# Four transformer-like layers in one kernel: tail reordered around single fillers, second attention quotient ahead of a weight fold, keys split 3/2, filler moved from image 0's centring

**Profile.** How to read it: one execution, slowest core, us unless ns; L and a number is a source line. 1 busy time by engine, 2 the same in 40 slices (tenths; PEclk the granted TensorE clock), 3 DMA queues, 4 the chain that set the end, 5 groups by cost and what they waited for, 6 DMA issues and landing times.

```text
span 205.8 us, 12916 instructions; the slowest of 8 cores (203.2 to 205.8 us)
## 1 busy us (share of the span) xinstructions
PE 189.3 (92%) x5898; PEld 160.8 (78%) x5898; DVE 147.2 (72%) x613; ACT 104.3 (51%) x358; POOL 11.4 (6%) x23
## 2 busy tenths in 40 slices
PE   8989899998989999999999999999999999999694
PEld 6647478667878888988888888988888888988373
DVE  2699877667767777787777777787777777787321
ACT  2576585260555445445555445445555445445380
POOL 5350700000000000000000000000000000000000
PEclk9999999999999999999999999999999999999969
DMA  2880000000000000000000000000000000000001
GB/s 73 178 233 26 5 0 2 3 0 6 3 3 2 0 0 0 0 0 0 2 2 0 0 0 0 0 2 0 0 0 0 0 2 0 2 0 3 3 0 38
DMA packets 1489, 3.01 MB, mean 15 GB/s; under 512 B 288, under 2 KB 800, under 8 KB 1472
## 3 DMA queue, kind: packets, MB, share of 16 engines
q1 hardware_dynamic: 1360, 2.69, 5.3%
q10 hardware_dynamic: 112, 0.11, 0.2%
HBM read 2.60 MB, written 0.20 MB: 14 GB/s over the span
## 4 chain that ended last, share of the span: by engine, by line
PE 68%; ACT 12%; DVE 10%; issue 3%; DMA 3%; POOL 2%; SPq 0%; POOLq 0%; DVEq 0%
PE image L1079 24%; PE image L1060 20%; PE sums L1094 9%; ACT ry L495 4%; ACT ry L493 4%; DVE hf L836 3%; PE image L1109 2%; POOL kb L360 2%; ACT sums L501 2%; PE image L1248 1%; DMA vec<-in_vec 1%; DVE rt L810 1%; PE image L1253 1%; DMA wrow<-in_wrow 1%; ACT sums L499 1%
## 5 line engine op out<-in xcount | busy, mean ns | idle before, releaser
L1060 PE MATMUL image<-hf,band 64*64 64x64 f32 x2352 | 60.9, 221 | 7.4 <-DVE hf L836 7.1
L1060 PEld LDWEIGHTS image<-hf,band 64*64 64x64 f32 x2352 | 52.0, 134 | 12.9 <-DVE hf L836 10.4
L1079 PE MATMUL image<-nf,band 64*64 64x64 f32 x2400 | 57.7, 221 | 0.5 <-DVE nf L804 0.5
L1079 PEld LDWEIGHTS image<-nf,band 64*64 64x64 f32 x2400 | 52.1, 134 | 2.3 <-DVE nf L804 0.7
L493 ACT ACTIVATE ry<-image 128x162 f32<-128x162 f32 (+1 forms) x96 | 26.2, 273 | 40.2 <-PE image L1060 38.7
L810 DVE SCALAR_TENSOR_TENSOR rt<-image,ry 128x162 f32<-128x162 f32 (+1 forms) x96 | 27.0, 281 | 21.3 <-ACT ry L495 18.7
L1094 PE MATMUL sums<-hf,con 128*64 128x64 f32 x600 | 33.0, 234 | 0.6 <-DVE hf L829 0.5
L495 ACT ACTIVATE ry<-ry 128x162 f32<-128x162 f32 (+1 forms) x96 | 29.3, 305 | 3.1
L836 DVE SCALAR_TENSOR_TENSOR hf<-sums,hf 128x128 f32<-128x128 f32 (+1 forms) x100 | 25.2, 253 | 6.1 <-ACT sums L501 5.5
L829 DVE SCALAR_TENSOR_TENSOR hf<-image,hf 128x128 f32<-128x128 f32 (+1 forms) x100 | 25.2, 253 | 5.7 <-PE image L1079 5.7
L1094 PEld LDWEIGHTS sums<-hf,con 128*64 128x64 f32 x600 | 23.5, 136 | 7.4 <-DVE hf L829 0.9
(11 more groups left out here) (187 smaller groups left out, 159.8 us busy)
## 6 DMA issues: line engine op xcount, KB each, us to landing
band<-in_band SPq DMA_DIRECT2D x1, 768.0 KB, 10.0
con<-in_con SPq DMA_DIRECT2D x1, 504.0 KB, 5.6
w<-in_w SPq DMA_DIRECT2D x1, 336.0 KB, 11.2
w<-in_w SPq DMA_DIRECT2D x1, 288.0 KB, 10.5
xw<-in_xw SPq DMA_DIRECT2D x1, 192.0 KB, 3.0
x<-in_x SPq DMA_DIRECT2D x1, 192.0 KB, 10.9
out<-out_t SPq DMA_DIRECT2D x2, 96.0 KB, 1.7
wqkv<-in_wqkv ACTq DMA_DIRECT2D x1, 108.0 KB, 3.2
```

The source lines that it names most:

```text
L1060: mm = nc.tensor.matmul(outer(out, dy, dx), band[rows, 1, c, n], square(hf[rows, j, c]), start=(n == 0), stop=(n == len(NEAR) - 1), skip_g ...
L1079: mm = nc.tensor.matmul(square(out), band[rows, 0, q, n], outer(nf[rows, j, q], dy, dx), start=(n == 0), stop=(n == len(NEAR) - 1), skip_g ...
```

**Starting point.**

- time, median of 3 (lowest to highest): 209.27 us (207.63 to 209.83)
- profiled execution: time / span of its slowest core, core 1: 207.57 / 205.8 us
- spans of the eight cores: 203.2 to 205.8 us
- granted clock by core, 0 to 7: 1.000, 0.992, 1.000, 1.000, 1.000, 0.992, 0.992, 0.999
- TensorE, VectorE, ScalarE, GpSimd busy: 92%, 72%, 51%, 6%

**Computes.**

```python
# L0: shifted-window attention (8 heads, 8x8 windows), then an MLP, both with residual
h = rms(x, n1); qkv = windows(h) @ w_qkv + b_qkv
h = x + windows_back(softmax(q k^T / sqrt(12)) v @ w_proj + b_proj)
x = h + gelu(rms(h, n2) @ w_mlp1 + b_mlp1) @ w_mlp2 + b_mlp2
# L1: depthwise 3x3, weights rounded to powers of two, x rounded down to 2^-16
x = depthwise(floor_fixed(x), pow2(weight)) + bias
# L2: a gate per channel from mean, max and min
x = sigmoid(logits(mean(x), max(x), min(x))[:, :, None, None] + x)
# L3: 25 iterations of a non-negative factorisation, then layernorm and an MLP
u = maximum(layernorm_channels(x, g1, b1), EPS); w = abs(Wc) / sums; u = u / channel_sum(u)
h = 1/96
for _ in range(25):
    h = h * conv(u / maximum(conv_transposed(h, w), EPS), w)    # 6 groups, 3x3
    h = h / channel_sum(h)
x = x + h
return x + gelu(layernorm(x, g2, b2) @ w_fc1 + b_fc1) @ w_fc2 + b_fc2
```

**Modification.** The diff makes these edits, in order of time. Keys of image 0 are split 3 on VectorE, 2 on ScalarE and 3 on GpSimd, in place of 4, 1 and 3. The second quotient and both attention residuals stand ahead of the fold of the norm weight into the MLP weights on VectorE; TensorE projects both images before it makes the bias products; fillers there go from (1, 1) to 2 ahead of the projections and (0, 4) behind the variances. Contraction of image 0 comes before the last two expansions of image 1. The two fillers ahead of image 0's centring go, one comes behind the gate of image 1, one more behind each variance. GpSimd makes the bias and clamp of image 1's normalised input. In the tail, ScalarE squares image 1 before it takes image 0's logarithm, TensorE has one or two fillers between the steps and waits for each part of the factors by itself, and the products of the last MLP are interleaved as in the first.

```diff
...
 NWIN = WSIDE * WSIDE
 HPAIRS = HEADS // 2
-DVE_KEYS, ACT_KEYS = (4, 1), (1, 3)
+DVE_KEYS, ACT_KEYS = (3, 1), (2, 3)
 HROWS = 32
 OUTR = HPAIRS * HROWS
...
         LN1, PUT, PUT_SUM = (3, 4), (5, 6), (7, 3)
         SUM = (6, 7)
         BACK, LN2 = (0, 3), (1, 4)
-        K1, K2 = ((2, 0, 6), (5, 3, 7)), (1, 4)
+        K1, K2, FILL = ((2, 0, 6), (5, 3, 7)), (1, 4), 2
         sums = [bank[SUM[j]][:, 0:BCOL] for j in range(IMGS)]
...
                 w_out = band[:, 0, c].rearrange("p n (s o) -> p (n s) o", o=GC)
                 nc.gpsimd.tensor_tensor(w_out, w_out, wrec[:, c * GC:c * GC + GC].unsqueeze(1)
                                         .to_broadcast([128, len(NEAR) * SLOTS, GC]), ALU.mult).then_inc(S["w_norm"], 1)
+
+            pool.wait_ge(S["h_g"], 2)
+            nc.gpsimd.tensor_scalar(zx[:, 1], zx[:, 1], v(V_B1), EPS, ALU.add, ALU.max).then_inc(S["h_xm"], 1)
         @block.scalar
         def _(act):
...
                 nc.scalar.activation(sq2[:, h, :], sq2[:, h, :], ACT.Exp, scale=-0.5).then_inc(S["j_rs"], 1)
             centred_square(0)
+            centred_square(1)
             log_variance(0)
             inverse_deviation(0)
-            centred_square(1)
             log_variance(1)
             inverse_deviation(1)
             load_functions(act, GELU_SET)
...
             after(8)
             nc.vector.tensor_tensor(pw, l1i[:, 1, :].bitcast(F32), up, ALU.mult).then_inc(S["tap"], 1)
             absolute_weights(1, 0)
-            dve.wait_ge(S["ld_w96"], 16)
-            nc.vector.tensor_scalar(wm1, wm1, v(V_N2), None, ALU.mult).then_inc(S["m1_fold"], 1)
             over_sums(1)
             dve.wait_ge(S["ld_x"], 16)
             dve.wait_ge(S["b_pbs"], 1)
             attention_residual(0)
             after(9)
             nc.vector.tensor_tensor(pw, pw, sg, ALU.mult).then_inc(S["tap"], 1)
+            attention_residual(1)
+            dve.wait_ge(S["ld_w96"], 16)
+            nc.vector.tensor_scalar(wm1, wm1, v(V_N2), None, ALU.mult).then_inc(S["m1_fold"], 1)
             dve.wait_ge(S["k_bias"], 1)
             nc.vector.tensor_tensor(bf1[:, :], bank[BIAS][:, 0:MT], v(V_BF1, MT, 128), ALU.add).then_inc(S["k_bf"], 1)
-            attention_residual(1)
             absolute_weights(2, 1)
             absolute_weights(2, 0)
...
                 dve.wait_ge(S["h_rs"], j + 1)
                 nc.vector.scalar_tensor_tensor(out=zx[:, j], in0=zc[:, :] if j else bank[LN1[0]][0:DIM, 0:PIX], scalar=v(V_G1), in1=zr[:, j],
                                                op0=ALU.mult, op1=ALU.mult).then_inc(S["h_g"], 1)
-                dve.wait_ge(S["h_g"], j + 1)
-                nc.vector.tensor_scalar(zx[:, j], zx[:, j], v(V_B1), EPS, ALU.add, ALU.max).then_inc(S["h_xm"], 1)
+                if j == 0:
+                    dve.wait_ge(S["h_g"], 1)
+                    nc.vector.tensor_scalar(zx[:, 0], zx[:, 0], v(V_B1), EPS, ALU.add, ALU.max).then_inc(S["h_xm"], 1)
             def placed_input(j):
...
             update(ITERS - 1, 1, 1)
             update(ITERS - 1, 1, 0)
             normalise(ITERS - 1, 0, 1)
+            normalise(ITERS - 1, 1, 0)
             normalise(ITERS - 1, 1, 1)
-            normalise(ITERS - 1, 1, 0)
             for j in range(IMGS):
                 dve.wait_ge(S["j_back"], j + 1)
...
             attend_sums(3)
             attend_values(2)
             attend_values(3)
+            keep_busy(2, PROB[2])
             project_out(0)
+            project_out(1)
             pe.wait_ge(S["ld_w96"], 16)
             for m in range(MT):
                 mm = nc.tensor.matmul(bank[BIAS][:, m:m + 1], wf1[:, m * 128:m * 128 + 128], v(V_B2), start=True, stop=True)
             mm.then_inc(S["k_bias"], 1)
-            project_out(1)
             for j in range(IMGS):
                 pe.wait_ge(S["c_sq"], j + 1)
                 nc.tensor.matmul(bank[VAR_C[j]][0:DIM, 0:PIX], mean_mat, sq[:, j, :], start=True, stop=True).then_inc(S["c_var"], 1)
-                keep_busy(1, 3)
+                keep_busy((0, 4)[j], SCORE[3])
             pe.wait_ge(S["m1_fold"], 1)
             def expand(j, m):
                 nc.tensor.matmul(bank[F1[j][m]][:, 0:PIX], wm1[:, m * 128:m * 128 + 128], xn[:, j, :],
...
             for m in range(MT):
                 expand(0, m)
             pe.wait_ge(S["c_xn"], 2)
-            for m in range(MT - 1):
-                expand(1, m)
+            expand(1, 0)
             pe.wait_ge(S["k_bf"], 1)
             for m in range(MT):
                 mm = contract(0, m)
             mm.then_inc(S["d_f2"], 1)
-            expand(1, MT - 1)
+            for m in range(1, MT):
+                expand(1, m)
             for m in range(MT):
                 mm = contract(1, m)
             mm.then_inc(S["d_f2"], 1)
...
             pe.wait_ge(S["d_x1"], IMGS)
             for j in range(IMGS):
                 cleared(PUT[j], PAIRS * OCOL)
-            keep_busy(2, PUT[1], PIX)
             centred(0)
             pe.wait_ge(S["g_lgs"], 1)
             gate(1)
+            keep_busy(1, PUT[1], PIX)
             gate_logits(1)
             variance(0)
-            keep_busy(1, PUT[1], PIX)
+            keep_busy(2, PUT[1], PIX)
             centred(1)
             pe.wait_ge(S["g_lgs"], IMGS)
             cleared(PUT_SUM[0], OCOL)
             keep_busy(3, PUT[1], PIX)
             variance(1)
-            keep_busy(1, PUT[1], PIX)
+            keep_busy(2, PUT[1], PIX)
             pe.wait_ge(S["h_g"], 1)
             cleared(PUT_SUM[1], OCOL)
...
             correlations_and_sums()
             sums_of_image_1()
-            pe.wait_ge(S["k_fold"], 1)
-            for h in range(IMGS):
-                pe.wait_ge(S[f"hn_four{h}"], 1)
-                pe.wait_ge(S[f"hn_two{h}"], 1)
-                for s, (row, col) in enumerate(PIXELS):
-                    for c in range(PAIRS):
-                        mm = nc.tensor.matmul(parity(bank[BACK[h]][c * PCH:c * PCH + PCH, 0:PIX].unsqueeze(1), 0, row, col), back(s),
-                                              square(hf[:, h, c]), start=True, stop=True)
+            def to_channels(h):
+                for n, part in enumerate(PARTS):
+                    pe.wait_ge(S[f"hn_{('four', 'two')[n]}{h}"], 1)
+                    for s, (row, col) in enumerate(PIXELS):
+                        for c in range(part.start, part.stop):
+                            mm = nc.tensor.matmul(parity(bank[BACK[h]][c * PCH:c * PCH + PCH, 0:PIX].unsqueeze(1), 0, row, col), back(s),
+                                                  square(hf[:, h, c]), start=True, stop=True)
                 mm.then_inc(S["j_back"], 1)
-            for h in range(IMGS):
+
+            def centred_sum(h):
                 pe.wait_ge(S["j_z2"], h + 1)
                 nc.tensor.matmul(bank[LN2[h]][0:DIM, 0:PIX], centre_mat, z2[:, h, :], start=True, stop=True).then_inc(S["j_c"], 1)
-            for h in range(IMGS):
+
+            def squares_mean(h):
                 pe.wait_ge(S["j_sq"], h + 1)
                 nc.tensor.matmul(bank[LN2[h]][0:DIM, PIX:2 * PIX], mean_mat, sq2[:, h, :], start=True, stop=True).then_inc(S["j_var"], 1)
-            keep_busy(0, 0)
-            for h in range(IMGS):
-                pe.wait_ge(S["j_yn"], h + 1)
-                for m in range(MT):
-                    nc.tensor.matmul(bank[K1[h][m]][:, 0:PIX], wf1[:, m * 128:m * 128 + 128], yn[:, h, :], start=True, stop=True
-                                     ).then_inc(S["k_f1"], 1)
-            for h in range(2):
-                for m in range(MT):
-                    pe.wait_ge(S["k_g"], h * MT + m + 1)
-                    mm = nc.tensor.matmul(bank[K2[h]][0:DIM, 0:PIX], wf2[:, m, :], hid2[:, h, m, :], start=(m == 0), stop=(m == MT - 1))
-                mm.then_inc(S["k_f2"], 1)
+
+            def widen(h, m):
+                nc.tensor.matmul(bank[K1[h][m]][:, 0:PIX], wf1[:, m * 128:m * 128 + 128], yn[:, h, :], start=True, stop=True
+                                 ).then_inc(S["k_f1"], 1)
+
+            def narrow(h, m):
+                pe.wait_ge(S["k_g"], h * MT + m + 1)
+                return nc.tensor.matmul(bank[K2[h]][0:DIM, 0:PIX], wf2[:, m, :], hid2[:, h, m, :], start=(m == 0), stop=(m == MT - 1))
+
+            to_channels(0)
+            keep_busy(1, FILL)
+            to_channels(1)
+            keep_busy(1, FILL)
+            centred_sum(0)
+            keep_busy(1, FILL)
+            centred_sum(1)
+            squares_mean(0)
+            keep_busy(1, FILL)
+            squares_mean(1)
+            keep_busy(2, FILL)
+            pe.wait_ge(S["k_fold"], 1)
+            pe.wait_ge(S["j_yn"], 1)
+            for m in range(MT):
+                widen(0, m)
+            pe.wait_ge(S["j_yn"], 2)
+            for m in range(MT - 1):
+                widen(1, m)
+            for m in range(MT):
+                mm = narrow(0, m)
+            mm.then_inc(S["k_f2"], 1)
+            widen(1, MT - 1)
+            for m in range(MT):
```

(2 more changed lines are left out.)

**Predicted.** The chain of waits between engines in the first 48 us and last 14 was taken to decide; 2.65 us ahead of the loop plus 2.2 in the tail made 4.85, counted as 4.3: 205.0 us, between 202.8 and 207.1.

**After the run.** New time over old: 0.9841, so faster.

| | before | after |
|---|---|---|
| time, median (lowest to highest) | 209.04 us (207.63 to 209.83) | 205.64 us (205.37 to 205.95) |
| ratio to before | | 0.9841, 95% interval 0.9802 to 0.9879 |
| profiled execution: time / span of its slowest core | 207.57 / 205.8 us | 205.45 / 203.7 us |
| spans of the eight cores | 203.2 to 205.8 us | 202.1 to 203.7 us |
| granted clock, lowest of the cores | 0.992 | 1.000 |

The account below looks back on a forecast made before the run.

Parts of the forecast that it names:

- The fall in the tail: Tail: TensorE falls to near 1.2 GHz after waiting for ScalarE; new fillers close that wait, 1.2 of 1.7 us counted visible.
- Squaring image 1 first: Tail, ScalarE: square ahead of image 0's logarithm and exponential lets table load and GELUs go about 1.0 us sooner.
- The two terms of attention: Ahead of the loop, VectorE: one key less, about 0.45 us, and the MLP weight fold moved later, about 0.9.
- One key less on VectorE: Ahead of the loop: one of image 0's four keys leaves VectorE, ScalarE and GpSimd still end in time; about 0.45 us.
- The fold of the MLP weights behind the residuals: Ahead of the loop: the 0.88 us fold, moved behind second quotient and residuals, fills a VectorE wait; about 0.9 us.
- Three terms ahead of the loop: Centring fillers removed, about 0.7 us; image 0 contracted before the last two expansions, 0.3; image 1's clamp off VectorE, 0.3.
- The removed fillers at image 0's centring: Ahead of the loop: two fillers, 0.63 us, go; gate, logits, sigmoid and table load move up about 0.7 us.
- Contracting image 0 before the last two expansions: Ahead of the loop: this order of contraction and expansions gives an estimated 0.3 us.
- The clamp of image 1 on GpSimd: Ahead of the loop: the 0.35 us clamp leaves VectorE just ahead of image 0's sums; about 0.3 us.
- new waits: Whole kernel: some ends turn into new waits, so 4.3 us is counted of the 4.85 us sum.
- The strongest case against the change: Clock falls ahead of loop, 1.7 us a time; tail's fall stays, moved steps gain nothing: 211.0 us; over 1% slower 0.04.

**Why the total was close and most of its terms were not.**

The kernel went from 209.04 to 205.64 us, 3.40 us less. The main cause is TensorE's granted clock, which fell to its lower level of 1.2 GHz in two places before the change and in neither after. Cores that kept 2.4 GHz throughout took 203.9 us before and 202.85 after, so the new order of work is worth about 1.05 us by itself. The other 2.35 us by difference are the clock on whichever core is slowest: in the kernel before, a core that fell in the tail took 1.2 us longer, and one at a mean clock of 0.984 took 3.0. The Trainium skill ("TensorE: Matmul & The Clock Gate", Part 1: The HAM clock gate) says that the gate that follows TensorE's activity passes either all clock pulses or half of them, and no ratio between; the windows that lie wholly within a fall show 0.50, so the traces agree.

**The fall ahead of the loop was missed.** The prediction counted a clock cost in the tail alone, because the one profiled execution had none elsewhere. In 38 of 43 further executions of the kernel before, some core averaged 0.986 or less. A profile caught one such core at half clock from 24 to 31 us, between attention and the first MLP. With the old tail and only the changed front the kernel took 206.97 us, without any core under 0.992. A sign of it was there: the profiled execution took 207.57 us, while the median was 209.27.

What removed that fall is less idle time of TensorE between attention and the first MLP, and both the order and the fillers took some away. The table adds up TensorE's idle pieces of 0.15 us or more there, on a core that kept its clock; they are the same to 0.02 us on all such cores of a profile.

| kernel | idle pieces, us | sum | executions with a core at 0.986 or less |
|---|---|---|---|
| before | 0.52, 0.18, 0.17, 0.49 | 1.36 | 38 of 43 |
| new order, old fillers | 0.51, 0.60 | 1.11 | 4 of 12 (207.83 us) |
| all new, only the weight fold in its old place | 0.74, 0.16 | 0.90 | 1 of 4 (206.92 us) |
| old order, new fillers | 0.18, 0.17, 0.18 | 0.53 | 2 of 12 (207.98 us) |
| changed | 0.37 | 0.37 | 0 of 4 (205.64 us) |

Two lines of the kernel before show its two longer pieces (core 1):

```profile
21.44 0.67 PE L980 MATMUL image<-ao,w 128*96 128x256 f32 x2 [0.52 <-DVE ao L624]
...
26.14 1.53 PE L1031 MATMUL image<-xn,w 96*128 96x256 f32 x6 [0.49 <-DVE xn L675]
```

The counts miss shorter falls: with the fold put back three of eight profiled cores fell, at a mean clock of 0.992. What amount of waiting is safe is not settled, since four to twelve executions are few for something that comes and goes, and the bias products, which moved as well, were not tried alone.

**The fall in the tail was rightly foreseen and wrongly explained.** The prediction put 1.2 us on it, and said that new fillers would end it by closing TensorE's wait. A fallen core lost 1.3 us (11.5 against 10.2 from the last normalisation to the last output). But with all six tail fillers removed no profiled core fell in the tail, and it was 9.7 us long instead of 10.0. In the old order, the same number of fillers kept the clock and made the tail 0.8 us longer, for no gain (ratio 0.9997). The order is enough: with the square of image 1 in front, the longest wait of TensorE in the tail without fillers is 0.88 us, where it was 1.19.

**Squaring image 1 first was over-counted.** The prediction gave it 1.0 us since the table load and the GELUs follow sooner. They did start 0.6 us sooner, and 1.1 us without the fillers, but the tail at full clock shrank by 0.2 only, or 0.5 without fillers. From the first expansion on TensorE works through twelve products nearly without a gap, 5.5 us in either order of expansions and contractions, and sets the end itself. With all expansions first the time was 205.55 us, no different from 205.64.

**The two terms of attention held.** One key less on VectorE was put at 0.45 us; with the key put back the loop ended 0.4 us later, and the kernel took 206.15 us against 205.64, a difference that four executions of each hardly tell from noise. The fold of the MLP weights behind the residuals was put at 0.9; with the fold put back full-clock cores took 0.7 us more, and three of four executions 206.38 to 207.22 us, clock included (the fourth took 211.46). Part of it is that the fold itself takes 0.46 us in its new place and 0.88 in the old, on all eight cores. In the old place GpSimd's product of two tensors runs beside it for 0.67 us and takes 1.01 us itself; in the new one the end of such a product runs beside it for 0.24 us and the product takes 0.73. The Trainium skill ("GPSIMD Engine Reference", 1. Specifications) says that GpSimd shares its SBUF interfaces with VectorE and contends with it when VectorE runs in a two-port mode or reads two SBUF inputs; the durations of both agree with that, though no run here moves the product alone.

**Three terms ahead of the loop were too large.** The removed fillers at image 0's centring, put at 0.7 us, gave about 0.45 by the traces, because the centring then waited 0.41 us for ScalarE. Contracting image 0 before the last two expansions, put at a gain of 0.3, has the wrong sign by the traces: the first GELU is 1.1 us sooner than before and the first tap only 0.85. About 0.1 of that loss comes with the new fillers, as the old order shows when it is given them. The clamp of image 1 on GpSimd, put at 0.3, gave about 0.05: it took 1.14 us there, and the step that it was to let forward, the sums of image 0, waited for TensorE's product instead. These three rest on traces, not on runs of their own. Ahead of the loop 2.65 us were summed; 1.3 arrived at the first update of the factors and 1.1 at the end of the loop.

So the forecast of 205.0 us was close partly by luck. It summed 4.85 us and took off 0.55 for new waits. The order was over-counted by 2.6 us (3.65 against some 1.05), and the fall that was not seen gave back 1.15 (2.35 against 1.2). The strongest case against the change, that the clock would now fall ahead of the loop because fillers had gone, did not come: none of its four executions had a core under 0.999.

**What to carry to other kernels.**

Where the time varies by more than the changes under study, look at the clock of every core in many executions, not at one profile: here a fall came on one to a few of the eight cores, in most executions, and the slowest core sets the time. Shorten TensorE's waits by order first and add fillers only where a wait is left, since a filler on the path costs its own duration (0.3 us in this tail) and, in a stretch that TensorE already bounds, brings nothing. Before an instruction moves to another engine or place, look for what will run beside it.

**What the runs showed of the hardware.**

- The clock fell after short waits: in the tail of before after TensorE had been idle for 1.19 us in one piece, and between attention and MLP, with the fold put back, after 0.74 us in one piece. It was then at half for 3 to 7 us though TensorE was busy. On other cores of the same execution the same code kept the clock. In the tail without fillers TensorE was idle for 0.88 us in one piece and none of the eight profiled cores fell.
- The same VectorE instruction, 96 x 384 in float32, took 0.88 us where GpSimd's product of two tensors ran beside it for 0.67 us, and 0.46 where it did so for 0.24. GpSimd's clamp of 96 x 256 with two constants took 1.14 us, its keys of the same size, also two constants, 0.54 to 0.84.
- The first two turns of the loop took 11.5 to 12.3 us together on the cores of the changed kernel and 12.5 to 13.4 with the old fillers ahead of the loop, while all later turns stayed at 5.78 to 5.79. The second turn alone went from 5.79 to 6.49 us between the cores of one execution. TensorE was held by nothing recorded. That its instructions arrived late is a guess that was not tested.
